# Four-layer graph network: TensorE signals per step, chunks looked up by products moved, last rows of layer 3 fetched into another buffer

**Trace summary.** How to read it: one execution, slowest core, us unless ns; L and a number is a source line. 1 busy time by engine, 2 the same in 40 slices (tenths; PEclk the granted TensorE clock), 3 DMA queues, 4 the chain that set the end, 5 groups by cost and what they waited for, 6 DMA issues and landing times.

```text
span 1956.9 us, 22511 instructions
## 1 busy us (share of the span) xinstructions
PE 1461.4 (75%) x6831; PEld 1167.0 (60%) x6831; DVE 1539.9 (79%) x2419; ACT 939.6 (48%) x1219; POOL 1276.2 (65%) x1304
## 2 busy tenths in 40 slices
PE   1088887978666777777773299999976639999993
PEld 0077776867554555555552277777755328888782
DVE  6978888767656888899996867777758668999994
ACT  1055554545247776767743154445537414444440
POOL 6877776767215777777776177777750617777776
PEclk9999998999867888888886599999986559999996
DMA  5437773433223555555555134443455412434332
GB/s 132 118 84 185 191 204 98 126 111 104 92 79 92 178 188 170 183 177 180 186 177 157 31 78 98 97 97 89 91 123 173 136 30 76 110 92 113 96 92 75
DMA packets 269792, 240.15 MB, mean 123 GB/s; under 512 B 146061, under 2 KB 215070, under 8 KB 269422
## 3 DMA queue, kind: packets, MB, share of 16 engines
q1 hardware_dynamic: 224189, 171.16, 30.2%
q0 software_dynamic: 41312, 53.83, 12.0%
q10 hardware_dynamic: 4176, 13.78, 1.8%
HBM read 126.46 MB, written 112.17 MB: 122 GB/s over the span
## 4 chain that ended last, share of the span: by engine, by line
DVE 29%; POOL 26%; PE 23%; issue 15%; DMA 4%; ACT 3%; SPq 1%; DVEq 0%; POOLq 0%; ACTq 0%
POOL gathered L723 24%; PE psum L944 5%; DVE spare L1867 3%; PE psum L1066 3%; PE psum L1119 3%; PE psum L898 2%; DVE arena L2067 2%; DVE arena L2084 2%; POOL arena L775 2%; PE psum L1021 2%; DMA gathered<-table,idx 1%; DVE scan_ring L2216 1%; DVE spare L2216 1%; PE psum L1044 1%; PE psum L820 1%
## 5 line engine op out<-in xcount | busy, mean ns | idle before, releaser
L723 POOL DMA_INDIRECT gathered<-table,idx x1168 | 1146.8, 982 | 541.9 <-issue 357.3
L1867 DVE COPY_PREDICATED spare<-spare,psum 64x512 f32<-64x512 uint8 x372 | 273.9, 736 | 150.3 <-ACT spare L1524 107.6
L1119 PE MATMUL psum<-rounded 128*128 128x512 f32 x1144 | 272.8, 395 | 19.8 <-DVEq L1916 19.8
L1119 PEld LDWEIGHTS psum<-rounded 128*128 128x128 f32 x1144 | 212.9, 189 | 63.4 <-DVEq L1916 20.2
L1524 ACT ACTIVATE spare<-psum 64x512 f32<-64x512 f32 x82 | 48.4, 590 | 295.7 <-PE psum L1119 295.2
L1879 DVE TENSOR_SCALAR_CACHE_REDUCE rounded<-spare,rowcol 128x1024 fp32r<-128x1024 uint16 x144 | 177.5, 1267 | 0.2
L775 POOL DMA_INDIRECT arena<-scan,rowidx x75 | 85.3, 1138 | 122.3 <-issue 90.9
L944 PE MATMUL psum<-rounded 128*128 128x512 f32 x444 | 119.4, 416 | 8.5 <-DVE spare L1867 8.5
L1119 PE MATMUL psum<-rounded_keep 128*128 128x512 f32 x456 | 121.0, 414 | 0.0
L1248 ACT ACTIVATE ostage<-psum 128x512 f32<-128x512 f32 x104 | 60.4, 596 | 111.1 <-PE psum L927 91.3
L944 PEld LDWEIGHTS psum<-rounded 128*128 128x128 f32 x444 | 86.2, 197 | 30.7 <-DVE spare L1867 12.8
(11 more groups left out here) (344 smaller groups left out, 3282.4 us busy)
## 6 DMA issues: line engine op xcount, KB each, us to landing
scan<-ostage SPq DMA_DIRECT2D x130, 256.0 KB, 2.3
scan<-arena SPq DMA_DIRECT2D x52, 512.0 KB
gathered<-table,idx POOLq DMA_INDIRECT x1168
spare<-src_row SPq DMA_DIRECT2D x124, 128.0 KB, 3.4
d_mlp<-arena ACTq DMA_DIRECT2D x26, 512.0 KB, 2.9
arena<-d_mlp SPq DMA_DIRECT2D x52, 256.0 KB, 2.9
maxima<-arena SPq DMA_DIRECT2D x52, 256.0 KB, 3.3
ea<-in_edge_attr SPq DMA_DIRECT2D x104, 128.0 KB
```

The source lines that it names most:

```text
L723: pool.indirect_dma_start(out=out[:, j, hf, :], out_offset=None, in_=tab[layer], in_offset=bass.IndirectOffsetOnAxis(ap=idx[:, j, hf * NCH ...
L1119: last = nc.tensor.matmul(P[:, bank + t, :], parts[layer][n][:, b:b + 2, :].rearrange("p b d -> p (b d)"), tile(layer, m, u)[:, hf * CH:(h ...
L1867: picked = v.copy_predicated(rows[m % 2][halves[hf], :], quarter[m % 2][halves[hf], q - 1, :], P[halves[q % 2], banks[q // 2], :])
```

**Old kernel.**

| what | value |
| --- | --- |
| median of 3 runs | 1956.93 us (1956.58 to 1961.01) |
| the profiled execution: its own time, its span | 1958.79 us, 1956.9 us |
| TensorE matmul busy | 1461.4 us (75%) |
| VectorE busy | 1539.9 us (79%) |
| GpSimd busy | 1276.2 us (65%) |
| ScalarE busy | 939.6 us (48%) |
| `L723` indirect gathers | 1168, 1146.8 us, 982 ns each |
| chain that ended last | VectorE 29%, GpSimd 26%, TensorE 23%, issue 15%, DMA 4%, ScalarE 3% |
| layer 1 / 2 / 3 / last, roughly | 100-600 / 600-1110 / 1110-1600 / 1600-1957 us |

**Computes.**

```python
for layer in (_L0_gnn_ref, _L1_gnn_ref, _L2_gnn_ref, _L3_gnn_ref):   # arguments left out
    h = jnp.maximum(_layernorm(x, axis=-1), 0.0)
    x = x + layer(h, ...)

# layer 1 (L0): mean over edges of h[src] * edge_weight, two linear maps
# layer 2 (L1): d = gelu(ln(gelu(ln(edge_attr_3 @ Wd1)) @ Wd2))
#               logits = w1[dst] - w2[src] + d; softmax per target node
#               out = segment_sum(a * (w3[src] + d), dst)
# layer 3 (L2): msg = silu(batchnorm(concat(h[src], edge_attr_64) @ W1)); mean; a second such MLP
# layer 4 (L3): out = segment_sum(h[src], dst)
```

**Change tried.** In layer 1 (`L0`) TensorE increments one semaphore at the end of the transposes of a step instead of one per kind of result, and the norm transposes stand behind the one-hot products. In layer 2 (`L1`) likewise; the logits are made two chunks ahead in two banks, values come before the output transposes, and there are three split buffers. In layer 3 (`L2`) one signal per chunk covers sum and edge-feature transposes, which are made two chunks ahead; one-hot tiles stay signalled one by one. In the last layer (`L3`) signals come once per group. In layers 2 and 4 one-hot tiles are released in two lots. The chunks of `MULTIPLIED` move (the last layer has 23 instead of 22), as do the four steps of `DOUBLE`. The last rows of layer 3 go to `arena` instead of `agg`.

```diff
-MULTIPLIED = {... 1: list(range(1, NCH - 1, 6)), ... 3: [c for c in range(NCH) if c % 12 in (0, 2, 5, 7, 9)]}
+MULTIPLIED = {... 1: list(range(3, NCH, 6)), ... 3: [n * (NCH - 1) // 22 for n in range(23)]}
-DOUBLE = (37, 41, 45, 49)
+DOUBLE = (37, 42, 45, 48)
+LOT = 4
...
-        wsplit = [a(2 * CH) for _ in range(2)]
+        wsplit = [a(2 * CH) for _ in range(3)]
...
# GpSimd: last rows of layer 3
-                pool.wait_ge(S("L2 pair stored", slot), past(8, 32))
-            last_rows(2, agg, D)
+                pool.wait_ge(S("L2 pair stored", slot), past(1, 32))
+            last_rows(2, arena[:, 0:NV], D)
...
# TensorE, layer 1
-            for c in range(NCH):
+            for c in range(NSTEP):
                 if c in FETCHED[0]:
-                    l0_in(c)
+                    last = l0_in(c)
                 if COUNTED <= c < COUNTED + NB:
                     l0_count(c)
                 l0_ends(c)
                 if c:
-                    l0_out((c - 1) // 2, (c - 1) % 2)
+                    last = l0_out((c - 1) // 2, (c - 1) % 2)
+                last.then_inc(S("L0 steps"), 1)
...
                 for u in UNITS[c]:
-                    l0_unit(u)
+                    if u % 2 == 0 and 1 <= u // 2 <= NIT:
+                        l0_mlp2(u // 2 - 1)
+                    if u < NCH:
+                        l0_mlp1(u // 2, u % 2)
...
                 l0_multiply_after(c)
+                for u in UNITS[c]:
+                    if u >= 4:
+                        last = l0_norm_transpose(u // 2 - 2, u % 2)
+                        if c in DOUBLE and u == UNITS[c][0]:
+                            last.then_inc(S("L0 steps"), 1)
...
# TensorE, layer 2
-            l1_logits(0)
+            for c in range(2):
+                l1_logits(c).then_inc(S("L1 steps", c), 1)
             for c in range(NCH):
-                if c + 1 < NCH:
-                    l1_logits(c + 1)
+                if c + 2 < NCH:
+                    l1_logits(c + 2)
+                last = l1_values(c)
                 if c:
-                    l1_out((c - 1) // 2, (c - 1) % 2)
-                l1_values(c)
+                    last = l1_out((c - 1) // 2, (c - 1) % 2)
+                last.then_inc(S("L1 steps", c % 2), 1)
                 l1_multiply_after(c)
...
# TensorE, layer 3
             def l2_chunk(c):
                 k = c % 2
-                if c + 1 < NCH:
-                    ea_transposes(c + 1)
                 pe.wait_ge(S("eaT copied", k), past(c // 2 + 1))
                 pe.wait_ge(S("hidden made", k), past(c // 2))
-                nc.tensor.matmul(P[:, 2 + k, :], W[:, W1B, :], eaT[k][:, :], start=True, stop=True) \
-                    .then_inc(S("ea product made", k), 1)
+                last = nc.tensor.matmul(P[:, 2 + k, :], W[:, W1B, :], eaT[k][:, :], start=True, stop=True)
...
-                    last.then_inc(S("hidden summed", k), 1)
+                if c + 2 < NCH:
+                    last = ea_transposes(c + 2)
+                last.then_inc(S("hidden summed", k), 1)
...
# ScalarE, layer 2
             for c in range(NCH):
                 l1_first_quarters(c)
+                if c + 2 in FETCHED[1]:
+                    l1_split(c + 2)
                 act.wait_ge(S("diff made", c % 2), past(c // 2 + 1))
                 num = soft[c % 2][:, CH:2 * CH]
                 nc.scalar.activation(num, num, ACT.Exp)
-                if c + 1 in FETCHED[1]:
-                    l1_split(c + 1)
...
# VectorE, layer 1
-                    dve.wait_ge(S("in transposed", g % 2), n_in_transposed(0, g // 2 + 1))
+                    dve.wait_ge(*stepped(c))
                     made = P[:, 5, :]
                 dve.wait_ge(S("scanned", 1 - k), n_scanned(0, i + k))
-                dve.wait_ge(S("out transposed", k), n_out_transposed(0, i))
+                if c >= 2:
+                    dve.wait_ge(*stepped(c - 1))
...
# the last layer
-                last.then_inc(S("out transposed", k), 1)
+                if 2 * i + k in l3_out_ends:
+                    last.then_inc(S("L3 rows out"), 1)
...
-                last.then_inc(S("in transposed", g % 2), 1)
+                if c + 1 not in l3_in_of:
+                    last.then_inc(S("L3 rows in"), 1)
```

More of the change, by code:

```diff
@@ L61 @@
 NU = -(-NB // 4)
-MULTIPLIED = {0: list(range(7, NCH, 4)), 1: list(range(1, NCH - 1, 6)), 2: [n * NCH // 19 for n in range(19)], 3: [c for c in range(NCH) if c % 12 in (0, 2, 5, 7, 9)]}
+MULTIPLIED = {0: list(range(7, NCH, 4)), 1: list(range(3, NCH, 6)), 2: [n * NCH // 19 for n in range(19)], 3: [n * (NCH - 1) // 22 for n in range(23)]}
 FETCHED = {layer: [c for c in range(NCH) if c not in some] for layer, some in MULTIPLIED.items()}
@@ L137, in many @@
             first = {"rows loaded": 32 * (chunks // 2), "quarters loaded": 32 * (chunks // 2), "quarters picked": chunks,
-                     "first quarter copied": chunks, "onehots used": chunks * NU, "first half multiplied": chunks,
+                     "first quarter copied": chunks, "onehots used": 0, "first half multiplied": 0,
                      "ACT onehots made": chunks * len(ACT_U[0]), "DVE onehots made": chunks * len(DVE_U[0]),
@@ L144, in n_used @@
         def n_used(layer, m, u):
-            n = m * NU + u + 1 - len(onehot[layer])
-            return n if n > 0 else None
+            n = m * NU + u - len(onehot[layer])
+            if n < 0:
+                return None
+            return n + 1 if layer == 2 else n // NU * 2 + (1 if n % NU < LOT else 2)
         def after(layer, m):
@@ L152, in after @@
             return range(some[m] + 1, some[m + 1])
+        l3_groups = [(c, *after(3, m)) for m, c in enumerate(MULTIPLIED[3])]
+        l3_in_of = {c: 1 + n for n, group in enumerate(g for g in l3_groups if g[1:]) for c in group[1:]}
+        l3_out_ends = [c for group in l3_groups for n, c in enumerate(group) if n >= 1 or len(group) == 1]
+        l3_out_of = {c: 1 + sum(1 for end_of in l3_out_ends if end_of < c) for c in range(NCH)}
         def n_last_rows(layer, part):
@@ L161, in n_scanned, with l1_done, stepped, half_stepped @@
             return n_chunks((0, 1, None, 2)[layer], n)
-        def n_out_transposed(layer, n):
-            return n_chunks((0, 1, None, 2)[layer], n)
         def n_evacuated(layer, n):
             return n_chunks((0, 1, None, 2)[layer], n)
[L169 to L172, removed]
+        def l1_done(c):
+            return S("L1 steps", c % 2), c // 2 + 2
+        def stepped(c):
+            return S("L0 steps"), c + 1 + sum(d < c for d in DOUBLE)
+        def half_stepped(c):
+            return S("L0 steps"), c + 2 + sum(d < c for d in DOUBLE)
+        def step_of(unit):
+            return next(c for c in range(NCH) if unit in UNITS[c])
+        def tile_free(m, u):
+            before, at_u = divmod(m * NU + u - len(onehot[0]), NU)
+            return stepped(multiplied_at(before, 1, at_u) + 1)
+        def multiplied_at(m, hf, u):
+            return MULTIPLIED[0][m] - (3, 2)[u >= LOT] - 2 * (hf == 0)
         stages = {
@@ L801, in _ @@
                 if g >= 4:
-                    pool.wait_ge(S("in transposed", g % 2), n_in_transposed(3, (g - 4) // 2 + 1))
+                    pool.wait_ge(S("L3 rows in"), l3_in_of[FETCHED[3][g - 4]])
                 gather_chunk(3, c % 2, c // 2, Gw(g % 2, D, g // 2 % 2), S("gathered", g % 4))
@@ L909, in l0_norm_transpose @@
                                                ident[:, :])
-                last.then_inc(S("norm transposed"), 1)
+                return last
             def l0_in(c):
@@ L947, in l0_multiply @@
                                                     start=(u == 0 and n == 0), stop=(b + 4 >= NB and n == 1))
[L948 to L951, removed]
             def l0_multiply_after(c):
@@ L1031, in l1_logits @@
                     for j in range(J):
[L1032 removed]
+                        last = nc.tensor.transpose(P[:, 2 * k, j::J], wsplit[g % 3][:, j * 128:(j + 1) * 128], ident[:, :])
                 else:
@@ L1035, in l1_logits @@
                     pe.wait_ge(S("L1 quarters picked", 1), m + 1)
-                    last = nc.tensor.matmul(P[:, 0, :], W[:, W2NEG, :], rows[m % 2], start=True, stop=True)
-                last.then_inc(S("L1 w2 transposed", k), 1)
+                    last = nc.tensor.matmul(P[:, 2 * k, :], W[:, W2NEG, :], rows[m % 2], start=True, stop=True)
+                return last
             def l1_values(c):
@@ L1052, in l1_values @@
                                             stop=True, skip_group_check=True)
-                last.then_inc(S("in transposed", k), 1)
+                return last
             def l1_multiply(m, hf, blocks):
@@ L1069, in l1_multiply @@
                                                     start=(u == 0 and n == 0), stop=(b + 4 >= NB and n == 1))
-                    if hf == 1:
+                    if hf == 1 and u in (LOT - 1, NU - 1):
                         last.then_inc(S("L1 onehots used"), 1)
```

(41 more changed lines are left out.)

103 lines of the change are left out of this document (45 added, 58 removed).

**Predicted.** Each layer was given its own limit: waits between engines in layer 1, VectorE in layer 2, TensorE and gathers in layer 3, TensorE in the last. 1956.9 - 8 - 4 - 10 + 6 = 1941 us, range 1920 to 1962 us.

**Effect.** Slower: a run takes 7.0% more time than it did.

The changed kernel takes 2095.91 us (median of 10 runs, 2088.31 to 2099.65) against 1956.76 us for the kernel before (10 runs, 1947.56 to 1970.97). The ratio is 1.070, with a 95% interval of 1.068 to 1.073: 7% slower, where 0.8% faster was forecast. The profiled executions span 2091.0 us after and 1956.9 us before, 134.1 us apart.

What follows compares the result with a forecast made beforehand.

Steps and rivals of the forecast that it cites:

- layer 3: Layer 3 before its last rows: TensorE (99%) and the gathers (80) are both full and neither loses work; no change.
- Layer 1: Layer 1: norm transposes behind the one-hot products stop TensorE standing still for VectorE's norms; 8 us gained, very uncertain.
- strongest way to the other side: Layer 1 costs 10 us instead of winning 8, layer 2 gains nothing, last layer pays 11 us in full: 1968 us.
- Layer 2: Layer 2: logits two chunks ahead and a third split buffer take waits off VectorE; only some 4 us won.
- Layer 3's last rows: End of layer 3: last-row fetches start some 35 us earlier and VectorE's 10.04 us wait goes; 10 us gained.
- The last layer: Last layer: one more multiplied chunk costs TensorE; eight fewer gathers and more even groups give part back; 6 us lost.

**Why the prediction was wrong.**

**The main cause** is in layer 3, and the prediction's sentence on it is the step that failed: TensorE and the gathers are both full and neither loses work, so no change. A full engine says nothing of how much slack its inputs have. The change moved the transposes of the edge features from the start of a chunk to the end of the one before it, ahead of a half multiply of some 6 us. The load of these features did not move. It stands in SyncE's queue behind a load of pick masks, which waits for VectorE's picks, and behind a load of one-hot rows, which waits for one-hot tiles. In one group read from both traces the features were used 5.4 us after their issue before the change, and no wait on them shows; after it they landed 3.5 us after the issue, and by then TensorE had stood idle for 4.4 us. Such waits came 17 times, 68.9 us in all. Behind 14 of them the granted clock had fallen, so that the next twelve products took about 4.4 us instead of 3.0, another 19 us. The signal that frees the gathers' buffers stood behind these transposes, so GpSimd waited 77.9 us as well. Layer 3 up to its scans took 447.6 us instead of 362.3. With only the order of that queue changed, the features' load first, the kernel took 2000.9 us instead of 2095.9, TensorE was back at 99 busy us in 100 and this part of layer 3 at 356.6 us, with the single signal per chunk still in place. That the late loads are the cause is shown; how much the single signal added by passing the delay on to the gathers is not.

The Trainium skill, in DMA: Bandwidth & Descriptors (Anatomy of one DMA — SWDGE (gpsimd) path), says that a DMA engine waits for no semaphore, since any such wait is done by the issuing sequencer before dispatch. The trace agrees: SyncE's queue stood 262.7 us at the mask load in layer 3, and the feature load was issued 1.2 us behind it.

**Layer 1** was forecast 8 us faster, since TensorE would stop standing still for the norms; it became 51.5 us longer, by the traces. With all of layer 1 put back the kernel took 2048.7 us, 47 us less. The forecast gain did not come: TensorE waited 20.9 us for norms before and 41.2 us after, now at the products of the second small layer instead of at the transposes. The prediction had named a cost, a scan that waits for the whole step, in its strongest way to the other side, at 10 us. That is a small part: a signal for the scan alone won 2 us or nothing. A signal for ScalarE's squares alone won about 12 us by the medians (5 by the ratios to the kernel before) and took VectorE's waits for them from 19.7 to 9.0 us; both together won 14 (8). The double steps, in which TensorE does two units of the small layers, had to move with the squares' wait on the step. The kernel before with only that constant changed was 8 us slower (1965.0 us), as TensorE has two new waits of 7.6 and 7.4 us for norms that VectorE makes in the same step. The prediction left both out. If these parts add up, some 25 to 35 us remain, and their cause is not settled. With both signals back TensorE still waits 39.5 us for norms, against 20.1 with all of layer 1 put back. The transposes' new place between products and input transposes, and the second gelu that now waits for a step signal, were not told apart: with the transposes put back alone the kernel was 36 us slower still (2132.3 us), because TensorE then waited 101.4 us for that gelu.

**Layer 2** was forecast 4 us faster and took 3.5 us longer, and it was longer in every trace with the change (546.3 to 553.4 us against 543.0 and 544.8). The waits that were to come off VectorE did: it waited 6.6 us for logits instead of 30.2. What the forecast lacked is that logits two chunks ahead need gathered rows earlier. ScalarE's waits for gathers grew from 3.8 to 61.4 us and TensorE's for ScalarE's copies from 72.0 to 104.2. No run shows that this turned the sign.

**Layer 3's last rows** were forecast to win 10 us by a start some 35 us earlier. The stretch from first scan to second MLP is 6.2 us shorter, and VectorE's wait of 10.04 us became 1.36 us. So the mechanism was right and the size too large: the fetches started 32.3 us behind the first scan instead of 47.6, 15 us earlier and not 35, since their first group still waits for stored scans. In the traces the scans themselves also take 66.5 us instead of 64.9, and VectorE waits 3.62 us for the row at the halves' border instead of 1.67 us.

**The last layer** was forecast 6 us slower for one more multiplied chunk, 11 us of work for TensorE with 5 given back. With the end of layer 3 it took 385.8 us in both traces. The work came: over the last layer, 353 us long in both, TensorE was busy 319.2 us instead of 307.2. But its last multiply started 26 us before the end instead of 38, so the work went into a time in which TensorE had been idle. The term that was mis-sized is what came back: all of it and not half.

**The range** (1920 to 1962 us) and the 0.77 for faster had no place for layer 3, since its stretch was read as safe. The strongest way to the other side came to 1968 us, 128 us short.

**What to carry to other kernels.**

When a consumer is moved ahead in an engine's order, look up who issues its loads and what stands ahead of them in that queue: a wait in a queue like SyncE's here holds every load behind it, whatever they need. The slack of an input is the time from its landing to its use, and an engine at 99% may have only some 2 us of it, as here, where the features were used 5.4 us after their issue and took about 3.5 us to land. When several signals become one, list for each waiter what it waited for before and what stands between that and the new signal, and look as well at what had to move to make the new signal safe.

**What the runs showed that was not expected.**

Putting the norm transposes of layer 1 back, which is undoing one part of the change, made the kernel 36 us slower than the whole change: two parts that each look bad can need each other. And one queue order, behind which no wait for features shows before the change, was worth 95 us after it by the medians (89 by the ratios), with no instruction of any computing engine changed.

TensorE's waits cost more than their own length. After a wait of 4.4 us for the features its granted clock over the next 4.9 us was 0.65 of 2.4 GHz, a mix of the levels 2.4 and 1.2 GHz, and twelve products took 4.58 us. With the feature load first the clock stayed at 1.00 and the same twelve took 3.00 us. Over 100 us of layer 3 the mean was 0.93 with the waits and 1.00 without.
